# Softmax parts of a graph layer: batches of 32 tiles (128 partitions) in place of 22 (88 partitions)

**Trace summary.** How to read it: one execution, slowest core, us unless ns; L and a number is a source line. 1 busy time by engine, 2 the same in 40 slices (tenths; PEclk the granted TensorE clock), 3 DMA queues, 4 the chain that set the end, 5 groups by cost and what they waited for, 6 DMA issues and landing times. The chain is left out here.

```text
span 3665.4 us, 62929 instructions
## 1 busy us (share of the span) xinstructions
PE 2608.0 (71%) x12452; PEld 1514.3 (41%) x12453; DVE 2205.1 (60%) x5166; ACT 1272.7 (35%) x4787; POOL 1829.8 (50%) x1867
## 2 busy tenths in 40 slices
PE   3993666662777777777776588886888455399995
PEld 2542444441222222222222443344333134299994
DVE  8664666661655555555555689987899826611113
ACT  0222333331333333333333166653666211033331
POOL 3006777775777777777777223321222452522221
PEclk6995555555776666666666599996999776599997
DMA  8237111112667776776767067742555773455555
GB/s 274 92 100 248 55 55 55 55 44 68 214 217 220 217 218 217 217 219 218 218 218 210 29 166 182 178 124 70 163 163 165 234 240 95 165 179 180 185 175 179
DMA packets 448504, 597.49 MB, mean 163 GB/s; under 512 B 105890, under 2 KB 382630, under 8 KB 447927
## 3 DMA queue, kind: packets, MB, share of 16 engines
q1 hardware_dynamic: 361570, 374.65, 34.3%
q0 software_dynamic: 76432, 212.70, 18.4%
q10 hardware_dynamic: 10436, 9.39, 0.8%
HBM read 422.25 MB, written 174.23 MB: 163 GB/s over the span
## 5 line engine op out<-in xcount | busy, mean ns | idle before, releaser
L1201 PE MATMUL ps_dst<-wide,node_hot 128*128 x880 | 680.9, 945 | 38.6 <-ACT xn L1141 37.0
L1473 PE MATMUL ps_key<-xn,key_hot 128*128 128x260 f32 x1760 | 580.6, 432 | 112.6 <-DVE acc L1449 90.8
L1012 POOL DMA_INDIRECT messages_to_src<-xn,slot_st x440 | 429.7, 977 | 148.1 <-issue 133.2
L1002 POOL DMA_INDIRECT kv<-node_rows,row_st x440 | 427.4, 971 | 145.3 <-issue 124.3
L752 POOL DMA_INDIRECT edge_records<-rec_st,place x416 | 404.7, 973 | 126.8 <-issue 126.8
L1201 PEld LDWEIGHTS ps_dst<-wide,node_hot 128*128 128x128 f32 x880 | 264.1, 316 | 461.7 <-issue 461.7
L1473 PEld LDWEIGHTS ps_key<-xn,key_hot 128*128 128x128 f32 x1760 | 266.3, 189 | 426.5 <-DVE acc L1449 278.8
L1449 DVE TENSOR_TENSOR acc<-acc,ps_key 128x260 f32 x880 | 371.5, 422 | 21.3 <-PE ps_key L1473 12.5
L1441 DVE TENSOR_SCALAR key_hot<-lane,rel 128x128 f32<-128x128 f32 x880 | 325.1, 370 | 54.8 <-PE ps_key L1473 40.3
L1417 POOL TENSOR_TENSOR xn<-xn,att_src 128x448 f32<-128x448 f32 x110 | 103.6, 942 | 321.1 <-DMA xn<-messages_to_src 321.1
L1417 POOL TENSOR_TENSOR xn<-xn,scores 128x448 f32<-128x448 f32 x110 | 103.4, 940 | 289.9 <-DMA xn<-messages_to_dst 289.9
(11 more groups left out here) (391 smaller groups left out, 5021.3 us busy)
## 6 DMA issues: line engine op xcount, KB each, us to landing
w<-in_L_ffn_W SPq DMA_DIRECT2D x57, 1024.0 KB, 5.4
messages_to_dst<-kv SPq DMA_DIRECT2D x110, 512.0 KB, 3.0
xn<-messages_to_dst SPq DMA_DIRECT2D x110, 512.0 KB, 3.8
xn<-messages_to_src SPq DMA_DIRECT2D x110, 512.0 KB, 3.6
lo_row<-lo_rows SPq DMA_DIRECT2D x52, 512.0 KB, 3.7
rel_row<-rel_rows SPq DMA_DIRECT2D x110, 128.0 KB, 4.8
kvq_by_type<-qkv SPq DMA_DIRECT2D x43, 252.0 KB, 2.0
w<-in_L_ffn_W SPq DMA_DIRECT2D x1, 8192.0 KB, 28.6
```

Source lines behind the costliest of these rows:

```text
L1002: pool.indirect_dma_start(kv[:, s, g, 0:ROW], None, kvq_dram[:, :], bass.IndirectOffsetOnAxis(ap=row_st[:, s, g:g + 1], axis=0)).then_inc( ...
L1012: pool.indirect_dma_start(to_src_dram[:, :], bass.IndirectOffsetOnAxis(ap=slot_st[:, s, g:g + 1], axis=0), msg[:, s, g, :], None).then_inc ...
L1201: last = pe.matmul(ps_dst[:, g, 0:ROW], node_hot[:, h, g, :], tab[:, ds(at[g], 1), :].rearrange("p o c -> p (o c)"), start=True, stop=True)
L1473: pe.matmul(ps_key[:, g, 0:d.MSG], key_hot[:, a.slot(2), g, :], ring[:, a.slot(4), g, :], start=True, stop=True).then_inc(summed, 1)
```

**Starting point.**

| what | value |
|---|---|
| time, median of 3 runs | 3674.73 us (3667.91 to 3677.22) |
| profiled execution, its own time | 3668.17 us |
| span of the profiled execution | 3665.4 us |
| soften(0), stretch read in the trace | about 2041 to 2100 us |
| soften(1), stretch read in the trace | 2455 to 2532 us |
| granted TensorE clock, 2040 to 2100 us and 2455 to 2532 us | 0.50 and 0.51 of full |
| granted TensorE clock, 2100 to 2440 us (add_up(0)) | 0.96 |
| busy, whole span: TensorE, VectorE, ScalarE, GpSimd | 71%, 60%, 35%, 50% |

**Reference program.**

```python
def seg_softmax(att, idx, n):
    m = jax.ops.segment_max(att, idx, num_segments=n)
    e = jnp.exp(att - m[idx])
    s = jax.ops.segment_sum(e, idx, num_segments=n)
    return e / (s[idx] + 1e-16)

att = seg_softmax(att, col, n)        # way 0
att_i = seg_softmax(att_i, row, n)    # way 1
```

**Patch.** A batch holds 32 tiles (32 x 4 = 128 partitions). 440 tiles make 13 such batches and a last one of 24 tiles (96 partitions), 14 in place of 20. Since the last batch is shorter, the joined row of 1,760 values is moved in two pieces per direction, the 13 whole batches and the cut one: four transfers in place of two, on the way out and on the way back. The carry tile and the tile of the batch ends are cleared first, because the last batch leaves parts of them unwritten.

```diff
@@ -1231,12 +1231,15 @@
 
             def soften(way):
 
-                BT, BN = 22, ET // 22
+                BT, BN = 32, -(-ET // 32)
                 LB, RL = BT * H, ET * H
                 att = (att_dst, att_src)[way]
                 flat = xn[:].rearrange("p b c -> p (b c)")
                 key_row, end_row, carry_row = flat[:, 0:RL + 2 * H], flat[:, RL + 2 * H:2 * RL + 2 * H], flat[:, 2 * RL + 2 * H:3 * RL + 3 * H]
                 prefix, suffix = slice(0, 1), slice(32, 33)
+                tiles_to = lambda n: min((n + 1) * BT, ET)
+                rows_in = lambda n: (tiles_to(n) - n * BT) * H
+                whole_k, cut_r = BN - 1, rows_in(BN - 1)
                 tag = str(way)
                 with ExitStack() as ctx:
                     turned = sbuf(ctx, "turned" + tag, [LB, BN, 2, P + 1])
@@ -1269,11 +1272,13 @@
                         sp.dma_start(key_row[suffix, :], all_keys[0:1, :]).then_inc(keyrow_in, 16)
                         sp.wait_ge(ends_copied, 1)
                         for n, side in enumerate((prefix, suffix)):
-                            sp.dma_start(end_row[side, :].rearrange("o (k l) -> o k l", k=BN), ends_t[:, n, :]).then_inc(endrow_in, 16)
+                            sp.dma_start(end_row[side, 0:whole_k * LB].rearrange("o (k l) -> o k l", k=whole_k), ends_t[0:whole_k, n, :]).then_inc(endrow_in, 16)
+                            sp.dma_start(end_row[side, whole_k * LB:RL], ends_t[whole_k:BN, n, 0:cut_r]).then_inc(endrow_in, 16)
                         sp.wait_ge(carry_ready, 1)
                         for n, side in enumerate((prefix, suffix)):
-                            sp.dma_start(carry_t[:, n, :], carry_row[side, n * H:n * H + RL].rearrange("o (k l) -> o k l", k=BN)).then_inc(carry_in, 16)
-                        sp.wait_ge(carry_in, 32)
+                            sp.dma_start(carry_t[0:whole_k, n, :], carry_row[side, n * H:n * H + whole_k * LB].rearrange("o (k l) -> o k l", k=whole_k)).then_inc(carry_in, 16)
+                            sp.dma_start(carry_t[whole_k:BN, n, 0:cut_r], carry_row[side, n * H + whole_k * LB:n * H + RL]).then_inc(carry_in, 16)
+                        sp.wait_ge(carry_in, 64)
 
                     @block.gpsimd
                     def _(pool):
@@ -1299,18 +1304,22 @@
                             link(dve.tensor_scalar(keys[:, 1:ET + 1, :], att_back[:, :, H:H + 1].broadcast_to([P, ET, H]), STEP, None, ALU.mult))
                         dve.sem_inc(keys_set, 1)
                         dve.memset(carry_row[prefix, 0:H], LOWEST)
-                        link(dve.memset(carry_row[suffix, RL:RL + H], LOWEST))
+                        dve.memset(carry_row[suffix, RL:RL + H], LOWEST)
+                        dve.memset(carry_t[:], 0.0)
+                        link(dve.memset(ends_of[:], 0.0))
 
                         def run(k, first, last, kept):
 
-                            at, fall = turned[:, k, 0, 0:P], turned[:, k, 1, :]
-                            dve.tensor_tensor_scan(runs[:, k % 2, 0, :], fall[:, 0:P], at, first, ALU.add, ALU.max)
+                            rows = slice(0, rows_in(k))
+                            at, fall = turned[rows, k, 0, 0:P], turned[rows, k, 1, :]
+                            dve.tensor_tensor_scan(runs[rows, k % 2, 0, :], fall[:, 0:P], at, first, ALU.add, ALU.max)
                             return dve.tensor_tensor_scan(kept, fall[:, 1:P + 1][:, ::-1], at[:, ::-1], last, ALU.add, ALU.max)
 
                         for k in range(BN):
                             dve.wait_ge(turned_in, k + 1)
-                            link(run(k, LOWEST, LOWEST, runs[:, k % 2, 1, :]))
-                            last = dve.tensor_copy(ends_of[:, :, k], runs[:, k % 2, :, P - 1])
+                            rows = slice(0, rows_in(k))
+                            link(run(k, LOWEST, LOWEST, runs[rows, k % 2, 1, :]))
+                            last = dve.tensor_copy(ends_of[rows, :, k], runs[rows, k % 2, :, P - 1])
                         last.then_inc(ends_ready, 1)
                         if way:
                             link(dve.tensor_scalar(low[:], whole[:], P - 1, None, ALU.bitwise_and))
@@ -1321,7 +1330,7 @@
                         link(dve.tensor_tensor(key_row[suffix, H:RL + H], key_row[suffix, H:RL + H], key_row[suffix, 2 * H:RL + 2 * H], ALU.subtract))
                         dve.wait_ge(ends_turned, 1)
                         dve.tensor_copy(ends_t[:], ps_ends[0:BN, 0:2 * LB].rearrange("p (n l) -> p n l", n=2)).then_inc(ends_copied, 1)
-                        dve.wait_ge(endrow_in, 32)
+                        dve.wait_ge(endrow_in, 64)
                         for h in range(H):
                             every = slice(h, None, H)
                             dve.tensor_tensor_scan(carry_row[prefix, H:RL + H][:, every], key_row[prefix, 0:RL][:, every],
@@ -1332,31 +1341,33 @@
                         dve.wait_ge(carry_turned, 1)
                         link(dve.tensor_copy(carry[:], ps_ends[0:LB, 0:2 * BN].rearrange("p (n k) -> p n k", n=2)))
                         for k in range(BN):
-                            link(run(k, carry[:, 0, k:k + 1], carry[:, 1, k:k + 1], runs[:, k % 2, 1, ::-1]))
+                            rows = slice(0, rows_in(k))
+                            link(run(k, carry[rows, 0, k:k + 1], carry[rows, 1, k:k + 1], runs[rows, k % 2, 1, ::-1]))
                             if k >= 2:
                                 dve.wait_ge(drop_ready, k - 1)
-                            dve.tensor_tensor(top_of[:, k % 2, :], runs[:, k % 2, 0, :], runs[:, k % 2, 1, :], ALU.max).then_inc(top_ready, 1)
+                            dve.tensor_tensor(top_of[rows, k % 2, :], runs[rows, k % 2, 0, :], runs[rows, k % 2, 1, :], ALU.max).then_inc(top_ready, 1)
 
                     @block.scalar
                     def _(act):
                         for k in range(BN):
                             act.wait_ge(turned_out, k + 1)
-                            act.copy(turned[:, k, 0, 0:P], ps_a[0:LB, k % 2, 0:P])
-                            act.copy(turned[:, k, 1, :], ps_a[0:LB, k % 2, P:2 * P + 1]).then_inc(turned_in, 1)
+                            rows = slice(0, rows_in(k))
+                            act.copy(turned[rows, k, 0, 0:P], ps_a[rows, k % 2, 0:P])
+                            act.copy(turned[rows, k, 1, :], ps_a[rows, k % 2, P:2 * P + 1]).then_inc(turned_in, 1)
                         for k in range(BN):
                             act.wait_ge(drop_ready, k + 1)
-                            act.activation(att[:, k * BT:(k + 1) * BT, :].rearrange("p i h -> p (i h)"), ps_d[:, k % 2, 0:LB], ACT.Exp,
+                            act.activation(att[:, k * BT:tiles_to(k), :].rearrange("p i h -> p (i h)"), ps_d[:, k % 2, 0:rows_in(k)], ACT.Exp,
                                            scale=float(DK) ** -0.5).then_inc(weight_ready, 1)
 
                     @block.tensor
                     def _(pe):
                         pe.wait_ge(outer, 2)
                         pe.wait_ge(keys_set, 1)
-                        some = lambda t, at, k: t[:, at + k * BT:at + (k + 1) * BT, :].rearrange("p i h -> p (i h)")
+                        some = lambda t, at, k: t[:, at + k * BT:at + tiles_to(k), :].rearrange("p i h -> p (i h)")
                         for k in range(BN):
                             if k >= 2:
                                 pe.wait_ge(turned_in, k - 1)
-                            out_t = ps_a[0:LB, k % 2, :]
+                            out_t = ps_a[0:rows_in(k), k % 2, :]
                             pe.matmul(out_t[:, 0:P], some(att, 0, k), ident[:], start=True, stop=True)
                             pe.matmul(out_t[:, P:2 * P + 1], some(keys, 1, k), shift[:], start=True, stop=False, skip_group_check=True)
                             pe.matmul(out_t[:, P:P + 1], some(keys, 0, k), ident[:, P - 1:P], start=False, stop=False, skip_group_check=True)
@@ -1366,7 +1377,7 @@
                         for n in range(2):
                             last = pe.transpose(ps_ends[0:BN, n * LB:(n + 1) * LB], ends_of[:, n, :], ident[0:LB, 0:LB])
                         last.then_inc(ends_turned, 1)
-                        pe.wait_ge(carry_in, 32)
+                        pe.wait_ge(carry_in, 64)
                         pe.wait_ge(ends_copied, 1)
                         for n in range(2):
                             last = pe.transpose(ps_ends[0:LB, n * BN:(n + 1) * BN], carry_t[:, n, :], ident[0:BN, 0:BN])
@@ -1374,9 +1385,10 @@
                         for k in range(BN):
                             if k >= 2:
                                 pe.wait_ge(weight_ready, k - 1)
-                            pe.matmul(ps_d[:, k % 2, 0:LB], ident[:], some(att, 0, k), start=True, stop=False)
+                            rows = slice(0, rows_in(k))
+                            pe.matmul(ps_d[:, k % 2, rows], ident[:], some(att, 0, k), start=True, stop=False)
```

(2 more changed lines are left out.)

**After the run.** Run time went down by 0.57%.

The kernel with the change took 3650.06 us, median of 14 runs (3638.28 to 3661.28); the kernel before, measured on the same chip beside it, took 3672.12 us (14 runs, 3662.54 to 3689.47). The ratio is 0.9943, 95% interval 0.9928 to 0.9958, which is 20.9 us less (15 to 26 us); the two medians alone lie 22.1 us apart. It is faster, by more than the measurement is uncertain.

The account below looks back on a forecast made before the run. TensorE was taken to bound the first pass, VectorE the second, transfers the joining, with nothing beside the parts. Per part 5.1 + 6.5 - 0.2 - 3.0 = 8.4 us, twice 17 us, giving 3658 us, 8 times in 10 between 3650 and 3668.

Parts of the forecast that it names:

- First pass: Over all batches in each softmax part: TensorE sets the pace, 0.26 us more per batch but 14 batches, saving 5.1 us.
- Second pass: In each softmax part: VectorE's scans keep 1.09 us a batch whatever the partitions; six batches fewer save 6.5 us.
- The tail: End of the second pass: TensorE's products grow from 88 to 128 columns; 0.2 us allowed as a cost.
- Joining: Batch ends joined on one partition: four transfers in place of two add about 1.5 us each time, 3.0 us per part.
- The clears hide behind the first batch: In the softmax parts: clearing the carry and end tiles was claimed to hide behind the first batch.
- Nothing else runs beside the parts: Both softmax parts stand alone between stages, so their saving, 17 us in all, comes off the end one for one.
- The way to the other side: Softmax parts: load and multiplication times grow with columns, first pass 29.5 us, second saves 3.7 us; kernel ends at 3676 us.

**Why the prediction was right, and where its terms were off.**

The main cause of the measured outcome is the number of batches in the two softmax parts, each of which is a first pass over the batches, a joining of their ends on one partition, and a second pass over the batches. With the batch size alone put back to 22 tiles, and all else of the change kept, the two parts took 75.4 and 80.2 us; with 32 tiles 64.1 and 68.1 us. That is 23.4 us from the batch size. The moving of the joined row in two pieces gives 4.3 to 5.1 us of it back: with 32 tiles and the row padded and moved in one piece the parts took 61.7 and 66.2 us, 4.3 us less in all; with 22 tiles the two pieces cost 5.1 us. The parts together came out 18.3 us shorter than before (8.8 and 9.6 us); the kernel came out 20.9 us faster (15 to 26 us). The forecast was 17 us and 3658 us; measured were 3650.06 us against 3672.12 us for the kernel before in the same comparison.

The saving in the parts was forecast well, 17 us for 18.3 us. That the time itself lies inside the stated 3650 to 3668 us, by 0.06 us, is luck. Of the 8 us under the forecast 2.6 us are the kernel before, which measured 3672.12 us here and 3674.73 us in the runs that the forecast started from; 1.3 us are the parts; and some 4 us lie outside the parts, where nothing had been forecast and the runs show no cause.

- *First pass: TensorE sets the pace, the period grows from 1.45 to 1.71 us because four load pairs of 128 columns replace those of 88 and half of them hide; saving 5.1 us a part.* Right in its cause and its size: the period is 1.71 us, the saving 5.16 us in each part. The picture of two hidden and two exposed pairs isn't what the rows show: from one pair of loads to the next it was 0.30, 0.36, 0.43 and 0.36 us with 88 columns and is 0.42 to 0.43 us each with 128, so that the 0.27 us stand at three of the four steps, as 0.13, 0.07 and 0.07. The sum is the same. The idle time of ScalarE ahead of each copy was ended by TensorE in both kernels. The Trainium skill, page "TensorE: Matmul & The Clock Gate", section "LDWEIGHTS (loading the stationary operand)", states that a load's time goes with its columns and not with the contraction rows. The trace agrees: a pair of loads of the same product took 0.42 us with 88 columns, 0.44 with 96 and 0.55 with 128, while in the second pass a pair of 128 columns took 0.50 us with 88 rows and with 128 rows.
- *Second pass: VectorE's 1.09 us a batch does not depend on the partitions; six batches fewer save 6.5 us, less 0.2 us for a slower tail.* The mechanism held: the period was 1.09 to 1.10 us before and after, and the scan of 88 and of 128 partitions took 0.47 to 0.48 us. The tail was mis-sized: the stretch saved 6.76 and 6.79 us. TensorE's granted clock was 0.50 all through this pass before and rose to 1.00 in the course of it after, so that the last product ended sooner: from the start of VectorE's last maximum to ScalarE's last exponential 1.10 us before (2530.71 to 2531.81) and 0.84 us after (2516.90 to 2517.74). The tail gave 0.26 us where it was charged 0.2 us. Where the clock had fallen back to 0.50 ahead of the end (part two with the row in one piece, and part one when it alone was changed), these 0.84 us were 1.12 us and the second pass took 17.00 and 17.02 us instead of 16.7. So the gain at the tail is the clock's, and without it the tail would have cost 0.02 us.
- *Joining: four issues in place of two add 1.5 us at each of the two waits, 3.0 us a part.* The cause is right: undoing the split alone took back 2.5 and 2.1 us. The size was met in part one (+3.14 us) and too large in part two (+2.40 us). The issue of the short piece took 0.54 to 0.56 us and that of the 13 whole batches 0.77 us, so the four took 2.78 us where 3.0 had been assumed, and the wait for them grew by 1.1 us and not by 1.5. (With 22 tiles the short piece was the slower one, 0.79 us against 0.63.) In part one of the change one issue took 1.59 us where the others took 0.77, and 1.48 us in the second profile of the same kernel; in the kernel with the change in part one alone, whose part one has the same code, it took 0.79 us and the joining 17.25 us, not 18.05. So the match in part one rests on a slow issue whose cause is open. The sum also put at nothing what larger batches cost in the joining: 0.7 and 0.3 us, the row in one piece in both cases (15.59 and 15.20 us against 14.91).
- *The clears hide behind the first batch.* Right: with 22 tiles a batch and the clears kept the first passes took 34.49 and 39.19 us, as before.
- *Nothing else runs beside the parts, so their saving reaches the end one for one.* The traces fit it but the timing can't show it to the microsecond. The stages outside scatter by more than the missing 2.6 us: for unchanged code the message stage behind part two took 357.8 us in one profile and 365.4 us in the next, and the kernel against itself measured 0.9991 (0.9975 to 1.0008). What stays open is why two partial kernels came out 6.6 and 10 us faster than their stretches explain, which puts what their stretches ask for outside their intervals: 22 tiles in two pieces at 0.9996 (0.9986 to 1.0007) where 1.0014 follows from the parts, and 32 tiles in part one alone at 0.9955 (0.9939 to 0.9972) where 0.9982 follows. Both were compared with the same 15 runs of the old kernel. A small gain outside the parts that all changed kernels share isn't excluded; their profiles show none, as the stretches outside summed to 3507 to 3526 us with the change or a piece of it and to 3515 and 3520 us without.
- *The way to the other side, everything growing with the columns.* It did not happen: the first pass grew by 18% a batch and not by 45%, as its largest multiplication did not grow with the batch: that of 129 moving columns took 0.64 us with 88 and with 128 columns loaded. The second stayed VectorE's.

**What to carry to other kernels.**

Where an engine's time per batch runs along the free axis, as the scan's did here (0.47 us for 88 partitions, 0.48 us for 128), fill the partitions first: the price per batch stays and the number of batches falls. Look for the engine to which the partitions are columns; here TensorE's loads took back 3.6 us a part (14 x 0.26). An uneven last batch costs an issue per transfer on a path that waits for the last landing; padding the row to whole batches avoids it, and it is worth comparing a change of this size by stretches of the trace, which repeated within 0.03 us for the old kernel and within 0.13 us for the new one where whole times scatter by several us.

**What the runs showed of the hardware that was not expected.**

The granted clock of TensorE in the second pass. The windows of the kernel after, all engines, part two: first pass, first seven microseconds of the second pass, and its last eight. The columns are the window and its length, busy time and instructions of TensorE's multiplications, TensorE's loads, VectorE, ScalarE and GpSimd, granted clock, DMA share, GB/s.

```profile
2452.00:2483.00 31.00, 24.50 (x114) 23.95 (x114) 18.50 (x52) 6.09 (x28) 0.00 (x0) 0.50 0.00 1
2501.00:2508.00 7.00, 6.12 (x23) 5.11 (x24) 6.25 (x18) 1.11 (x4) 0.00 (x0) 0.50 0.00 0
2509.00:2517.00 8.00, 5.35 (x32) 3.85 (x30) 7.72 (x23) 2.22 (x8) 0.00 (x0) 1.00 0.00 1
```

The same view of the kernel before, the whole second pass:

```profile
2509.00:2532.00 23.00, 21.93 (x80) 18.35 (x79) 21.26 (x61) 4.81 (x20) 0.00 (x0) 0.50 0.00 0
```

With 88 columns the clock stayed at the lower of its two levels, 1.2 GHz, for all 23 us, with TensorE busy 95% of them; with 128 columns it rose to 2.4 GHz within the pass, though TensorE was busy 87% of the time ahead of that (6.12 of 7 us). It did so in all seven second passes with 32 tiles that were profiled, 5 to 8 us after their start, and in none of the seven with 22 tiles; with part one alone changed, one execution shows both. What makes the difference no run here shows. A pair of loads of 128 columns then took 0.30 us where it took 0.50, and the pass gained nothing by it but the quarter of a microsecond at its end, as VectorE sets its pace. In the first passes, which TensorE does pace, the clock was 0.50 in both kernels.

GpSimd's fill of the sums in part one stalls VectorE, but not in all it does. Timeline of the kernel after, part one:

```profile
2048.97 10.93 POOL L1289 MEMSET acc<- 128x13000 f32 x1 [0.96 <-DVEq L1305]
...
2051.82 0.40 DVE L1316 TENSOR_TENSOR_SCAN runs<-turned 128x128 f32<-128x128 f32 x1
2052.26 7.67 DVE L1322 COPY ends_of<-runs 128x2 f32<-128x2 f32 x1
...
2053.12 6.80 DVE L1315 TENSOR_TENSOR_SCAN runs<-turned 128x128 f32<-128x128 f32 x1
```

A scan that ran while the fill did took its usual 0.40 us. The copy of 2 elements per partition took 7.67 us, until the fill ended, where it takes 0.17 us otherwise; before the change it was 7.95 us. The scans behind the copy show 6.80 and 6.46 us and end with it; they stand behind it in VectorE's order, so these rows don't tell whether the fill held them too. The Trainium skill, page "GPSIMD Engine Reference", section "Specifications", states that GpSimd's way to SBUF is shared with VectorE, with contention for instructions in a two-port mode or with two inputs in SBUF. That the copy was held agrees with it if the copy ran in a two-port mode, which the trace doesn't name. The scan ahead of it reads two inputs in SBUF and was not held up, so for it, beside a fill that only writes, the measurement differs. The stall costs the first pass nothing: in the kernel after VectorE was waiting for ScalarE again, 0.77 us ahead of its batch, from 2066.83 us on, and the last batch's last loads began at 2072.43 us.
